# Attention scores as plain fp32 products in place of split (rounded and remainder) products, in an early-fusion transformer kernel on one core

**Profiler page.** One profiled execution on the slowest core, in us unless ns is written; L12 is line 12 of the kernel. 1 busy time (PEld: TensorE's weight loads), 2 busy tenths in 40 slices (PEclk: granted clock), 3 DMA queues, 4 the chain that ended last, 5 costly groups with the idle time before them and its releaser, 6 DMA issues.

```text
span 1546.6 us, 36424 instructions
## 1 busy us (share of the span) xinstructions
PE 1213.4 (78%) x8770; PEld 1094.2 (71%) x8771; DVE 1102.9 (71%) x3668; ACT 1049.4 (68%) x3071; POOL 885.5 (57%) x1653
## 2 busy tenths in 40 slices
PE   5898888888888888888888888888459999996000
PEld 4777777777777777777777777777359999996000
DVE  4877887788877888877888878886145445443887
ACT  2688777777777877777777777777035555553665
POOL 2136555556555556554565555565436666675998
PEclk8999999999999999999999999999579999998555
DMA  5001110010111010110010110100032222222454
GB/s 219 18 26 30 47 37 30 29 33 29 46 34 32 29 33 29 47 35 30 29 33 29 49 34 29 33 14 16 18 88 78 79 74 76 77 75 65 140 156 133
DMA packets 69517, 82.80 MB, mean 54 GB/s; under 512 B 11626, under 2 KB 59725, under 8 KB 68898
## 3 DMA queue, kind: packets, MB, share of 16 engines
q1 hardware_dynamic: 57216, 57.16, 12.6%
q0 software_dynamic: 11328, 19.07, 4.1%
q10 hardware_dynamic: 866, 5.55, 0.9%
HBM read 52.08 MB, written 30.65 MB: 53 GB/s over the span
## 4 chain that ended last, share of the span: by engine, by line
PE 40%; DVE 25%; issue 15%; POOL 8%; ACT 7%; DVEq 2%; DMA 1%; SPq 1%; ACTq 0%; POOLq 0%
PE PS L1464 9%; PE PS L1225 6%; PE PS L1311 4%; DVE rounded L929 4%; DVE nmax L965 4%; ACT E L682 3%; PE PS L1451 2%; PE PS L1452 2%; PE PS L1453 2%; DVE VP L916 2%; PE PS L1248 2%; DVE bst L871 2%; DVE sl L1024 2%; POOL rs L634 2%; DVE xn L896 2%
## 5 line engine op out<-in xcount | busy, mean ns | idle before, releaser
L1311 PE MATMUL PS<-AT,VP 128*128 128x273 f32 x1024 | 281.3, 397 | 0.0
L682 ACT ACTIVATE E<-PS,nmax 128x273 f32<-128x273 f32 x512 | 243.6, 482 | 36.5 <-DVE nmax L965 36.3
L965 DVE TENSOR_REDUCE nmax<-PS 128x2 f32<-128x546 f32 (+1 forms) x288 | 205.9, 715 | 73.5 <-PE PS L1273 73.5
L564 POOL DMA_INDIRECT dram_routed<-xr,slu x192 | 203.7, 1061 | 64.5 <-issue 64.5
L1271 PE MATMUL PS<-rounded 128*128 128x274 f32 (+1 forms) x576 | 209.1, 363 | 5.0 <-DVE rounded L934 3.1
L615 POOL DMA_INDIRECT dram_results<-arena,du x152 | 166.1, 1093 | 64.2 <-issue 54.6
L1311 PEld LDWEIGHTS PS<-AT,VP 128*128 128x128 f32 x1024 | 177.0, 193 | 21.0
L1291 PE MATMUL PS<-small,E 128*128 128x128 f32 x1024 | 157.6, 276 | 39.8 <-ACT ATR L716 39.8
L1272 PE MATMUL PS<-rounded 128*128 128x274 f32 (+1 forms) x576 | 169.4, 294 | 0.0
L1273 PE MATMUL PS<-rounded 128*128 128x274 f32 (+1 forms) x576 | 168.9, 293 | 0.0
L709 ACT COPY AT<-PS 128x512 f32<-128x512 f32 x256 | 151.3, 591 | 24.2 <-PE PS L1291 19.9
(11 more groups left out here) (194 smaller groups left out, 3144.7 us busy)
## 6 DMA issues: line engine op xcount, KB each, us to landing
arena<-in_x SPq DMA_DIRECT2D x32, 588.0 KB, 3.8
arena<-dram_routed SPq DMA_DIRECT2D x76, 144.0 KB, 2.2
stage<-dram_results SPq DMA_DIRECT2D x32, 196.0 KB
dram_h<-H SPq DMA_DIRECT2D x32, 147.0 KB
w1hl<-dram_h SPq DMA_DIRECT2D x32, 147.0 KB
out<-w1hl SPq DMA_DIRECT2D x32, 98.0 KB
dram_routed<-xr,slu POOLq DMA_INDIRECT x192, 2.3
stage<-dram_results SPq DMA_DIRECT2D x32, 77.0 KB
```

The lines of the kernel that those rows point to most:

```text
L564: g_.indirect_dma_start(out=routed, out_offset=bass.IndirectOffsetOnAxis(ap=slu[0:rows, par, k, t:t + 1], axis=0), in_=xr[0:rows, par, t, ...
L682: nc.scalar.activation(bank, PS[0:rows, 2 * ((par + u) % 2) + t, 0:N], ACT.Exp, bias=nmax[0:rows, u, t:t + 1], accum_out=esum[0:rows, u, t ...
L965: v.tensor_reduce(nmax[0:rows, u], PS[0:rows, b0:b0 + 2, 0:N], AX.X, ALU.max, negate=True).then_inc(S["max"], 1)
L1311: last = mm(acc, VP[:, par, g, c, :], AT[:, g, c, :], start=(g == 0 and c == 0), stop=False)
```

**Timings so far.**

- median of 3 runs: 1545.71 us (1542.67 to 1545.99)
- the profiled execution, its own time: 1548.41 us
- its span in the profile, first to last instruction: 1546.6 us
- TensorE busy: 1213.4 us (78%)
- VectorE busy: 1102.9 us (71%)
- ScalarE busy: 1049.4 us (68%)
- GpSimd busy: 885.5 us (57%)
- mean granted TensorE clock: 0.931 of full speed

**Task.**

```python
h = tok(x)                                   # 16 x 16 patches -> 196 tokens of 128
h = concatenate([h, txt], axis=1)            # (32, 273, 128)
# attention on layernorm(h): q, k, v of 8 heads of 16, q and k with a 2-d rope
logits = einsum('bhid,bhjd->bhij', q, k) * scale
logits = einsum('bhij,gh->bgij', logits, w_pre)
attn = softmax(logits, axis=-1)
attn = einsum('bhij,gh->bgij', attn, w_post)
out = einsum('bhij,bhjd->bhid', attn, v)     # then @ w_out.T + b_out
h = h + out
# experts: layer_norm, gate, the two best of 8 experts, gelu MLP of 512, layer_norm(x + combined)
h = h + ffn(layernorm(h))
```

**Change tried.** The scaled query and the key are used as they are, in fp32, and each tile of scores is one product of 273 columns in place of three of 274. `k_hi`, `k_lo`, `qr_hi`, `qr_lo` and `q_lo` are gone; ScalarE's `q_hi` now writes the scaled query in fp32 (`qs`). `kT` gets two buffers. The waits follow: `scores` waits for `qr`, `qk_sb` and `q_scaled`; GpSimd's rope sum and `rest_queries` wait for the scores that read their buffers.

```diff
-        rounded_ = sb("rounded", [D, 4 * NP + 8 * MQ + 2 * NH * RT], f32r)
+        rounded_ = sb("rounded", [D, 4 * FH + 4 * TT], f32r)
...
-        kT = sb("kT", [D, NP])
+        kT = sb("kT", [D, 2, NP])
         QR = 4
-        at = 0
-        khi, klo = (rounded_[:, i * 2 * NP:(i + 1) * 2 * NP].rearrange("p (u n) -> p u n", u=2) for i in range(2))
-        at = 4 * NP
-        qhi, qlo = (rounded_[:, at + i * QR * MQ:at + (i + 1) * QR * MQ].rearrange("p (u n) -> p u n", u=QR)
-                    for i in range(2))
-        at += 2 * QR * MQ
-        qrh, qrl = (rounded_[:, at + i * NH * RT:at + (i + 1) * NH * RT] for i in range(2))
+        qs = sb("qs", [D, QR, MQ])
...
             def rope_add(b, par, n):
                 pool.wait_ge(S["rope"], 4 * b + 2 * n + 2)
                 if n == 0:
                     if not below(b, 2):
-                        pool.wait_ge(S["q_lo"], NH * (b - 1))
+                        pool.wait_ge(S["q_scaled"], NH * (b - 1))
                         pool.wait_ge(S["qr"], b - 1)
                     dst = qT[:, par]
                 else:
-                    if not below(b, 1):
-                        pool.wait_ge(S["k_hi"], b)
-                        pool.wait_ge(S["k_lo"], b)
-                    dst = kT[:]
+                    if not below(b, 2):
+                        pool.wait_ge(S["scores_ps"], NU * (b - 1))
+                    dst = kT[:, par]
...
             def rest_queries(b, par):
                 pool.wait_ge(S["qk_sb"], 2 * b + 1)
                 if not below(b, 1):
-                    pool.wait_ge(S["qr_hi"], b)
-                    pool.wait_ge(S["qr_lo"], b)
+                    pool.wait_ge(S["scores_ps"], NU * (b - 1) + 1)
...
-                nc.scalar.activation(qhi[:, g % QR, :], qT[:, par, 0:MQ], ACT.Copy, scale=wpre[:, g:g + 1]
-                                     ).then_inc(S["q_hi"], 1)
+                nc.scalar.activation(qs[:, g % QR, :], qT[:, par, 0:MQ], ACT.Copy, scale=wpre[:, g:g + 1]
+                                     ).then_inc(S["q_scaled"], 1)
...
-                    if u == 8 and has["emb"]:
-                        k_hi(i + 1, 1 - par)
...
-                    if u == 7 and has["emb"]:
-                        qr_hi(i + 1)
...
-                        if u == 8:
-                            k_lo(i + 1, 1 - par)
-                            qr_lo(i + 1)
-                    lead = ahead_of(i, u, 2, has)
-                    if lead and lead[1] > 0:
-                        q_lo(lead[0], par if u + 2 < NU else 1 - par, lead[1] - 1)
...
             def scores(i, par, u):
                 if u == 0:
-                    pe.wait_ge(S["qr_lo"], i + 1)
-                    pe.wait_ge(S["k_lo"], i + 1)
+                    pe.wait_ge(S["qr"], i + 1)
+                    pe.wait_ge(S["qk_sb"], 2 * i + 2)
                 else:
-                    pe.wait_ge(S["q_lo"], NH * i + u)
+                    pe.wait_ge(S["q_scaled"], NH * i + u)
...
                 for t in range(2):
-                    rows, cols = (RM, slice(t * RM, (t + 1) * RM)) if u == 0 else (128, slice(t * 128, (t + 1) * 128))
-                    hi, lo = (qrh[:, cols], qrl[:, cols]) if u == 0 else (qhi[:, (u - 1) % QR, cols],
-                                                                          qlo[:, (u - 1) % QR, cols])
-                    o = PS[0:rows, 2 * ((par + u) % 2) + t, 0:NV]
-                    mm(o, hi, khi[:, par, 0:NV], start=True, stop=False)
-                    mm(o, hi, klo[:, par, 0:NV], start=False, stop=False)
-                    last = mm(o, lo, khi[:, par, 0:NV], start=False, stop=True)
+                    if u == 0:
+                        rows, q = RM, qrf[:].rearrange("p g n -> p (g n)")[:, t * RM:(t + 1) * RM]
+                    else:
+                        rows, q = 128, qs[:, (u - 1) % QR, t * 128:(t + 1) * 128]
+                    last = mm(PS[0:rows, 2 * ((par + u) % 2) + t, 0:N], q, kT[:, par, 0:N], start=True, stop=True)
                 last.then_inc(S["scores_ps"], 1)
```

More of the change, by code:

```diff
@@ L249, in early_fusion_kernel @@
             tok_ps xnT_ps qk_ps v_ps h0 bn1 bn2 bn3 stats1 stats2 stats3 rstd1 rstd1_steps xn xnT_sb hb rope qk_sb
-            k_hi k_lo q_hi q_lo qr qr_hi qr_lo vp scores_ps max exp recip probs probs_act own probsT_ps probsT_sb av_ps attn_sb proj_ps h1
+            q_scaled qr vp scores_ps max exp recip probs probs_act own probsT_ps probsT_sb av_ps attn_sb proj_ps h1
             rstd2 rstd2_steps y2 xhat x2T_ps x2T_sb gate_ps gate_sb top8 logit_gap gap_exp choice_steps masks both
@@ L739, in x2_T @@
                                      ).then_inc(S["x2T_sb"], 1)
[L741 to L745, removed]
             def normed2(j):
@@ L765, in _ @@
             normedT(0)
-            k_hi(0, 0)
-            qr_hi(0)
             q_hi(0, 0, 0)
@@ L923, in values @@
                                     wpost[0:RM, NH:NH + NR, :], ALU.mult).then_inc(S["vp_rest"], 1)
[L925 to L939, removed]
             def row_sums(i, u):
@@ L1039, in _ @@
                 values(0, 0, half)
-            k_lo(0, 0)
-            qr_lo(0)
             dve.wait_ge(S["bv_ps"], 1)
@@ L1052, in first_weights @@
                                        ).then_inc(S["weights_rounded"], 1)
-            q_lo(0, 0, 0)
             def step(i, par, has):
```

**Predicted.** No engine is full, so the order of hand-overs over four stretches bounds the kernel. -1.12 us an image over 29 steps (-32.5), -2.1 first image, -1.0 second and last: -35.6, 1510 us; range 1487 to 1538.

**Outcome.** The edit saved 3.3% of the run time.

The kernel after takes 1492.59 us in the median (4 runs, 1492.48 to 1497.27), the kernel before, beside it, 1544.19 (4 runs). The ratio is 0.967, with a 95% interval of 0.965 to 0.970: 51.6 us less. Forecast were 35.6 less, 1510 us, in a range of 1487 to 1538. The profiled execution of the kernel after, the longest of its four, took 1497.27 us, with a span of 1495.4, 51.2 less than before.

What follows compares the result with a forecast made beforehand.

Steps and rivals of the forecast that it cites:

- (b): GpSimd's unbroken run from the second norm to the routing columns, 609.48 to 618.60: -0.22 us an image.
- (a): VectorE from unit 3's maximum to the second norm's statistics, 600.38 to 609.40: two `q_lo` count, -0.80 us an image.
- (c): VectorE from `places` to the weighted values, 618.78 to 625.39: one `q_lo` less, -0.40 us an image.
- (d): TensorE without a wait, tokens to scores of unit 3, 625.39 to 633.46: two dearer units, +0.30 us an image.
- Rivals 2 and 4: 2: TensorE becomes the bound, about 1620 us, chance 0.12; 4: no difference, 1543 to 1548 us, chance 0.04.
- the clash: GpSimd's L553 runs inside VectorE's `k_lo`; without `k_lo` it is shorter, 456 to 235 ns: -0.22 us an image.
- Rival 3: GpSimd doesn't set (b); VectorE may slip past, casts and `k_lo` count: about -2.2 us an image, 1479 us, chance 0.08.
- the one behind unit 3's maximum ... gives nothing: In (a), this `q_lo` lies ahead of the reciprocal that ScalarE holds at 603.01, so removing it gives nothing.
- Rival 1: Small gain: the two `q_lo` of (a) don't count, held by ScalarE or GpSimd's first norm; 1534 us, chance 0.13.
- The hand-over to `places`: Between GpSimd's run and VectorE's `places`, which waits for `routed_cols`: no change forecast, 0.
- The start: First image: its first maximum no longer stands behind `k_lo` and `qr_lo`, near 28.2 and not 30.28: -2.1 us.

Runs made afterwards that it cites:

- three rounded products: Kernel after with three fp32r products of rounded query and rounded key for each tile in place of the fp32 one: 1484.36 us.
- two operands: Kernel after with key and query casts and VectorE remainders put back unused, two SBUF operands each: 1504.97 us; with one operand each: 1497.35 us.
- unit 3's dummy: Kernel after with one idle VectorE instruction of the removed `q_lo` shape behind the maximum of unit 3: 1504.52 us.
- one rounded product: Kernel after with each tile of scores one product of rounded query and rounded key, remainders left out: 1467.96 us.

**Why the prediction was right, and where its sizes were off.**

The sign, the mechanism and the range were right: TensorE got dearer by 0.15 us a unit and two units of it count; GpSimd holds (b); VectorE gives the gain in (a) and (c).

- Stretch (d): +0.30 forecast, +0.29 in the chain, 0.33 by the three rounded products. Rivals 2 and 4 fell with 0.92 us for four records and 42.7 us of waits left. The Trainium skill's page "FP8 and Floating Point Precision", section "TensorE Precision Notes", gave the prediction's estimate of +0.52, by its four passes; the measurement decides for less.
- Stretch (b): -0.22, as the clash predicted, and measured by itself with two operands and one. Rival 3 fell: `places` waits for GpSimd after the change, 2.04 us, and still 1.18 when GpSimd is spared the key's sum.
- Stretch (c): -0.40 forecast, -0.45 measured.
- Stretch (a): the sum was near, -0.80 against -0.93, but the step "the one behind unit 3's maximum ... gives nothing" was wrong. It looked at the reciprocal alone, which did move by only 0.14 (2.63 us behind the maximum before, 2.49 after). By itself unit 3's dummy costs 0.34, through the tokens' statistics and GpSimd's first norm. Unit 4's `q_lo` was counted at a full 0.40, and costs 0.14 beside unit 3's. So the pair was worth 0.48, and unit 5's some 0.40. That the sum came near is luck: one term too large and one left out made up for each other. Rival 1 named the first norm as a holder of VectorE; it acts, but not so that the gain goes.
- The hand-over to `places`, 0 forecast, gave 0.08. It was not GpSimd alone that held `places` before: a `q_lo` stood directly in front of it on VectorE, one step of 0.40 ahead of 618.78, and is gone.

```profile
618.38 0.48 DVE L929 SCALAR_TENSOR_TENSOR rounded<-qT,small,rounded 128x256 fp32r<-128x256 f32 x1
```

- The start: -2.1 for the first image, 2.73 measured at the first maximum. Up to the fifth image's norm it was 7.4 in all, where the prediction had about 4.8 (2.6 for start and half the second image and 1.12 for each of the next two): 2.6 more. The terms are too small, or it is the clock: it was at the lower level from 28 to 32 us and from 45 to 53 in the kernel before, and not there in the kernel after. No run parts the two.

```profile
28.00:32.00 4.00, 3.39 (x16) 3.39 (x17) 2.26 (x6) 0.96 (x4) 0.98 (x1) 0.57 0.21 55
45.00:53.00 8.00, 6.83 (x25) 5.84 (x26) 7.89 (x15) 5.34 (x17) 0.94 (x4) 0.57 0.00 1
```

- Not foreseen: 4.6 us of the gain lie in three images in which the clock was at the lower level before and isn't after. That is what one execution of each showed; no run took that cause by itself.

So the 15.6 us that the span lost beyond the forecast are 27 x 0.26 = 7 in the steady images, 4.6 in the three with the lower clock, 2.6 up to the fifth image's norm, 1.1 behind the last image's norm (1.6, where 0.5 were forecast), and some 0.4 in the first and last of the 27. The forecast was a good two thirds of what was measured, and 4.6 us of what it lacked were in no term of its sum.

**What to carry to other kernels.**

Where no engine is full, split one period at the points where the chain changes its engine, and price each edit in its stretch alone: the same 0.92 us of TensorE was worth 29 us in one unit and none in another, and a fall of the clock over 1 us in one place and nothing in another. Follow not only what an instruction delays on its own engine, but also the side ways that leave it and come back (statistics, GpSimd, `xn`); instructions on two parallel ways can't be added up. When a light engine's run sets a stretch, look at what the other engines do to its instructions, and move work out of it.

**What the runs showed of the hardware beside that.**

- The clash of VectorE and GpSimd belongs to the moment: it lengthened L553 by 0.22 us before, `dd` by 0.22 in the experiment with two operands, and `cm` by 0.30 when the key's sum ran on VectorE. A GpSimd instruction may be hit though its line looks short elsewhere.
- The granted clock fell to 0.5 inside the steady stretch of the kernel before in three images of the profiled execution, each time at the tokens, and again in the kernel with one rounded product, at the two places shown above, behind waits of 2.28 and 1.4 us; in the kernel after, whose longest wait of TensorE in the view above is 1.2, not once between 25 us and the end of attention. The windows view of the kernel before at one of the three:

```profile
290.00:294.00 4.00, 2.38 (x16) 1.71 (x15) 4.00 (x7) 3.14 (x10) 2.94 (x3) 1.00 0.60 181
294.00:298.00 4.00, 4.00 (x23) 3.91 (x22) 2.27 (x7) 2.51 (x9) 3.09 (x4) 0.59 0.14 39
```

TensorE is busy 2.38 of 4 us, and then without a gap at a mean of 0.59. As waits of 1.4 us stand in the other images of that kernel too, with no fall behind them, what decides it stays open. A change that makes TensorE busier can so give time back at the clock, and one that spares it, as the single product, can lose some.
